# Mixture-of-experts stage, one expert a token: the third and fourth tile's weights are asked for behind the reads of those tiles' rows

## The chip, the cores and the metric

The kernel runs on one core of a Trainium2 chip. The metric is the device time of one execution in microseconds (us), lower is better. Before the change the median of three runs is 1821.74 us (1820.25 to 1822.46).

## What is computed

Twelve sublayers work on 2048 tokens of 128 numbers each. The change is in the code of the tenth and the twelfth, which are the same mixture of eight experts with one expert a token (each time added with a factor of one half):

```python
def _L3_ffn_ref(hidden_states, Wr, br, W1, b1, W2, b2, W3, b3):   # D = 128, E = 8
    x = hidden_states.reshape(-1, d)
    expert_mask = jax.nn.one_hot(jnp.argmax(x @ Wr + br, axis=-1), num_experts, dtype=x.dtype)
    out = jnp.zeros_like(x)
    for e in range(num_experts):
        h = jax.nn.gelu(x @ W1[e] + b1[e], approximate=False)    # 128 -> 512
        h = jax.nn.gelu(h @ W2[e] + b2[e], approximate=False)    # 512 -> 256
        y = h @ W3[e] + b3[e]                                    # 256 -> 128
        out = out + expert_mask[:, e:e + 1] * y
    return out.reshape(b, s, d)
...
x = x + 0.5 * _L3_ffn_ref(_layernorm(x, axis=-1), L3_ffn_Wr, ...)
x = x + _L3_attn_ref(_layernorm(x, axis=-1), ...)
x = x + 0.5 * _L3_ffn_ref(_layernorm(x, axis=-1), L3_ffn_Wr, ...)
```

## The kernel before, in words

Every engine runs one program that is written out by hand, in order; semaphores tie them together. There is no scheduler: what stands first in an engine's program is done first there. Twelve stages follow each other with a barrier between them, and the function `l3_ffn` makes two of them (stage numbers n = 9 and n = 11; the first lies between about 1277 and 1410 us of the profile, the second from 1700 us to the end).

Such a stage sorts the tokens by expert and then works through `NTL` = 15 tiles of 256 token slots, each tile with the weights of one expert.

- **Sorting.** DVE works out each token's expert, the expert of each tile (`te`) and each token's place (`slot`). POOL then scatters the token rows by place into the DRAM tensor `sorted` with 16 indirect DMAs (L2036), one behind the other; the semaphore `sorted_in` tells of the landing of all of them.
- **Rows of a tile.** The tiles 0 and 1 (`EARLY` = 2) don't wait for the scatter: PE gathers their rows with one-hot matrices that DVE makes (L1983 makes them, L1850 and L1851 multiply). From tile 2 on, SP reads the tile's rows `g` back from `sorted` (`load_g`, L2071) and PE transposes them (L187). The `g` of the tiles 0 and 1 is read too, but only for the row numbers in it, which POOL needs to scatter the tile's result (L2042).
- **Weights of a tile.** `load_w(i)` on SP reads the expert's number into a register and issues five DMAs (L2059 to L2063: W1 256 KB, W2 512 KB, W3 128 KB, two biases 3 KB and 64 KB; 963 KB together). Four sets of buffers `wb[i % 4]` take turns, so that the first four tiles need no buffer to come free.
- **Work of a tile.** ACT rounds the rows (`xxh`, L1914) and then the weights (`w1h` L1903, `w2h` L1906, behind the landing of all five DMAs of the tile), DVE makes the remainders (`xxl`, `w1l`, `w2l`: L1988 to L1993), PE multiplies (`up`: L95 to L97), ACT applies gelu, DVE splits again (L2002, L2004), PE multiplies (`down`, then `last` L1882), DVE adds the bias (`y`, L2011), and POOL scatters `y` into `token_y`.

The order of the tiles' steps on PE, ACT and DVE is one list, `steps`:

```python
steps = [("fetch", 0), ("fetch", 1), ("up", 0), ("up", 1), ("down", 0), ("down", 1), ("last", 0), ("fetch", 2), ("last", 1),
         ("up", 2), ("fetch", 3)]
for i in range(2, NTL):
    steps += [("down", i)] + [("up", i + 1)] * (i + 1 < NTL) + [("fetch", i + 2)] * (i + 2 < NTL) + [("last", i)]
```

In `fetch(i)` for i >= 2, ACT first does `xxh` and then waits for the tile's weights. On SP, `load_w(i)` for i >= 4 waits until tile i - 4 has used its buffers, and `load_g(i)` for i >= 5 waits until the result rows of tile i - 5 have landed.

Of the kernel before, what the change touches and what calls it, by code (L numbers as in the profile page):

```python
# [99 lines left out]
def build(nc, ins, out):  # L100
    ctx = ExitStack()
    with ctx:
# [194 lines left out]
        def finish_sp(q, m, c):  # L297
            if m == LAST:
                q.wait_ge(*xsum.at(m, c))
                q.e.dma_start(o_dram[:, 4 * c:4 * c + 4, :], x[:, 4 * c:4 * c + 4, :]).then_inc(*out_done.land())  # L300
# [1494 lines left out]
        def l3_ffn(n, pre, prepare):  # L1795
            m = n + 1
            NTL, EARLY, RING = 15, 2, len(y_land)
# [249 lines left out]
            def sp(q):  # L2047
                e = q.e

                def load_w(i):  # L2050
                    u, v, w, bc, b3 = wb[i % 4]
                    if i >= 4:
                        q.wait_ge(*l3_y.at(n, i - 4, 0))
                        q.wait_ge(*w_set.at(n, i - 4, 2))
                    q.wait_ge(*l3_te.at(n))
                    ex = bass.ds(0 if q.counting else e.value_load(te[0:1, i:i + 1].bitcast(I32), min_val=0, max_val=7), 1)
                    one = lambda name: ins[name][ex]
                    done = ex_load[i % 4]
                    e.dma_start(u, one("L3_ffn_W1").rearrange("a p n -> (a p) n")).then_inc(*done.land(n, i))  # L2059
                    e.dma_start(v, one("L3_ffn_W2").rearrange("a (k p) n -> (a p) k n", p=128)).then_inc(*done.land(n, i))  # L2060
                    e.dma_start(w, one("L3_ffn_W3").rearrange("a (k p) n -> (a p) k n", p=128)).then_inc(*done.land(n, i))
                    e.dma_start(bc, one("b12c").rearrange("a p n -> (a p) n")).then_inc(*done.land(n, i))
                    e.dma_start(b3, one("L3_ffn_b3").to_broadcast([128, 128])).then_inc(*done.land(n, i))  # L2063

                def load_g(i):
                    if i >= EARLY + 3:
                        q.wait_ge(*dispatched.at(n, i - 3))
                    if i >= RING:
                        q.wait_ge(*y_land[i % RING].at(n, i - RING))
                    q.wait_ge(*sorted_in.at(n))  # L2070
                    e.dma_start(gr[i % RING], G2[i]).then_inc(*(ids_in.land(n) if i < EARLY else g_load[i % 3].land(n, i)))  # L2071

                for i in range(4):
                    load_w(i)
                load_g(EARLY)
                load_g(EARLY + 1)
                for i in range(EARLY):
                    load_g(i)
                for i in range(NTL):
                    if EARLY + 2 <= i + 4 < NTL:  # L2080
                        load_g(i + 4)
                    if i + 4 < NTL:
                        load_w(i + 4)
                nxt.sp(q)
                for i in range(NTL - RING, NTL):
                    q.wait_ge(*y_land[i % RING].at(n, i))
                for c in range(CHUNKS):
                    e.dma_start(yg[:, 4 * c:4 * c + 4, :],
                                Yd[0:2048].rearrange("(t p) n -> p t n", p=128)[:, 4 * c:4 * c + 4, :]).then_inc(*y_back[c].land(n))
                for c in range(CHUNKS):  # L2090
                    finish_sp(q, m, c)
                nxt.late(q)

            def free(q, what):
                if what != "logits" and what >= 2:
                    q.wait_ge(*xt_set.at(m, what - 2))

            stage = Stage(pe, act, dve, pool, sp, {0: 4, 1: 5, 2: 4, 3: 5, "logits": 6}, free)
            return stage, nxt

# [882 lines left out]
```

## Time and profile before

| | us |
|---|---|
| median of three runs (lowest, highest) | 1821.74 (1820.25, 1822.46) |
| the profiled execution, first to last instruction | 1838.0 |
| PE busy in it | 1561.2 (85%) |
| DVE busy | 1242.3 (68%) |
| ACT busy | 1021.8 (56%) |
| POOL busy | 580.2 (32%) |
| mean granted TensorE clock | 0.901 of full speed |

The profiled execution is one execution by itself, recorded by the hardware profiler; no other time than its span is known of it. In the rows below, times are us from its first instruction, except where ns is written. The matmuls of a tile are pipelined, and their ends are modelled. A timeline row has start, duration, engine, line, operation, output<-inputs, shape; in brackets how long the engine had been idle before it, and what ended that.

### The profile page before, as it was taken

What the parts mean: (1) busy time and instruction counts of PE and PEld (TensorE: products, weight loads), DVE (VectorE), ACT (ScalarE), POOL (GpSimd) and SP (SyncE); (2) the same over time, 40 slices, a digit from 0 to 9 for tenths busy, and PEclk for the clock granted to TensorE, in tenths of its full rate; (3) what the DMA queues carried; (4) which work ended last, traced back from release to release, by engine and by line L of the source; (5) the groups of instructions that cost most, each with busy time, mean ns of one, the idle gap of its engine ahead of it and who ended that gap; (6) DMA issues with size and microseconds to landing.
All of it is one profiled execution on the core that took longest, in us unless ns stands there. A gap on an engine that the chain in (4) does not pass through costs nothing. (4 is left out here: it accounts for less than half of the span.)

```text
span 1838.0 us, 25642 instructions
## 1 busy us (share of the span) xinstructions
PE 1561.2 (85%) x9076; PEld 1073.3 (58%) x9076; DVE 1242.3 (68%) x2913; ACT 1021.8 (56%) x1842; POOL 580.2 (32%) x600
## 2 busy tenths in 40 slices
PE   4998699998799699849989966996796799996596
PEld 3777233333577578637879965985695222224586
DVE  5688689884688744473435956595685788883686
ACT  2653378786455355345537732763474378884274
POOL 3675200001377200023026725672434100002333
PEclk9999689999799799879989977996897699998698
DMA  3121634300221310010000000000663823300465
GB/s 110 47 70 31 115 42 53 53 1 1 76 72 39 113 44 1 0 44 4 1 1 11 1 1 0 2 1 14 163 193 93 180 35 52 52 1 1 129 199 151
DMA packets 99510, 101.07 MB, mean 55 GB/s; under 512 B 22960, under 2 KB 82904, under 8 KB 99097
## 3 DMA queue, kind: packets, MB, share of 16 engines
q1 hardware_dynamic: 96439, 93.39, 21.4%
q0 software_dynamic: 2944, 6.05, 0.9%
q8 instruction: 72, 1.18, 0.3%
q14 instruction: 55, 0.45, 0.1%
HBM read 87.60 MB, written 15.78 MB: 56 GB/s over the span
## 5 line engine op out<-in xcount | busy, mean ns | idle before, releaser
L2597 DVE TENSOR_REDUCE mx<-bank 128x1 f32<-128x512 f32 (+1 forms) x512 | 317.9, 679 | 62.4 <-PE bank L2382 62.1
L2530 ACT ACTIVATE e<-bank 128x512 f32<-128x512 f32 x512 | 267.1, 602 | 60.6 <-PE bank L2412 59.9
L2412 PE MATMUL bank<-qq,kk 99*128 99x512 bf16 (+1 forms) x512 | 164.0, 396 | 5.3 <-ACT e L2530 5.3
L1541 POOL TENSOR_TENSOR midl<-mid,midh 128x512 fp32r<-128x512 f32 (+1 forms) x96 | 125.9, 1318 | 78.4 <-ACT midh L1461 78.3
L2663 POOL TENSOR_TENSOR osb<-ot,rc 128x128 f32<-128x128 f32 x32 | 13.0, 407 | 422.8 <-DVE rc L2622 422.8
L2412 PEld LDWEIGHTS bank<-qq,kk 99*128 99x128 bf16 (+1 forms) x512 | 39.8, 98 | 161.9 <-ACT e L2530 136.6
L1046 DVE TENSOR_TENSOR hl<-q,hh 128x512 fp32r<-128x512 f32 x64 | 44.8, 700 | 125.9 <-ACT hh L1016 104.0
L95 PE MATMUL bank<-wdh,midh 128*128 128x256 f32 (+1 forms) x384 | 113.3, 295 | 9.7 <-DVE x L1525 9.7
L221 POOL TENSOR_SCALAR rs<-mv 128x4 f32<-128x4 f32 x48 | 11.4, 238 | 336.1 <-DVE mv L208 335.1
L96 PE MATMUL bank<-wdl,midh 128*128 128x256 f32 (+1 forms) x384 | 110.8, 289 | 0.0
L97 PE MATMUL bank<-wdh,midl 128*128 128x256 f32 (+1 forms) x384 | 110.6, 288 | 0.0
L187 PE MATMUL bank<-cf,xn 128*128 128x128 f32 x192 | 42.4, 366 | 76.2 <-DVE xn L240 46.9
L2042 POOL DMA_INDIRECT token_y<-y,g x60 | 61.5, 1025 | 135.1 <-DVE y L2011 124.4
L2382 PE MATMUL bank<-qq,kk 72*128 72x512 bf16 x256 | 89.9, 413 | 15.2 <-DVE mx L2597 7.7
L2382 PE MATMUL bank<-kk,qq 72*128 72x512 bf16 x256 | 93.4, 421 | 9.8 <-DMA kk<-scratch 7.3
L1456 ACT ACTIVATE mid<-bank,bu 128x512 f32<-128x512 f32 (+1 forms) x96 | 65.9, 687 | 64.2 <-PE bank L97 59.1
L97 PE MATMUL bank<-hh,h_l 128*128 128x512 f32 x256 | 99.6, 389 | 0.0
L2513 ACT CAST qq<-bank 3x512 bf16<-3x512 f32 (+1 forms) x128 | 74.0, 578 | 45.1 <-PE bank L2389 41.1
L613 ACT ACTIVATE q<-bank 128x512 f32<-128x512 f32 x96 | 57.3, 597 | 65.6 <-PE bank L97 64.0
L1525 DVE SCALAR_TENSOR_TENSOR x<-ysb,gate,x 128x128 f32<-128x128 f32 x176 | 89.6, 583 | 0.1
L261 ACT COPY xT<-bank 128x512 f32<-128x512 f32 x44 | 25.4, 583 | 115.0 <-PE bank L187 115.0
L712 DVE TENSOR_TENSOR q<-q,bank 128x512 f32<-128x512 f32 x96 | 63.7, 683 | 34.0 <-ACT q L613 33.0
(404 smaller groups left out, 4584.7 us busy)
## 6 DMA issues: line engine op xcount, KB each, us to landing
w<-in_L_ffn_W SPq DMA_DIRECT2D x30, 512.0 KB
w<-in_L_ffn_W SPq DMA_DIRECT2D x30, 256.0 KB
qq<-scratch SPq DMA_DIRECT2D x18, 384.0 KB
w<-in_L_ffn_w_kernel SPq DMA_DIRECT2D x16, 344.0 KB
w<-in_L_ffn_w_kernel SPq DMA_DIRECT2D x16, 320.0 KB
wo<-in_L_ffn_wo_kernel SPq DMA_DIRECT2D x16, 320.0 KB
sorted<-in_unsorted SPq DMA_DIRECT2D x2, 1935.0 KB, 11.0
g<-sorted SPq DMA_DIRECT2D x30, 129.0 KB, 2.6
```

The lines of the kernel that those rows point to most:

```text
L95: e.matmul(o, l[0], r[0], start=start, stop=False)
L96: e.matmul(o, l[0], r[1], start=False, stop=False)
L97: return e.matmul(o, l[1], r[0], start=False, stop=stop)
L712: e.tensor_tensor(v, v, up_bank(i, f)[1] if f < 5 else up_bank(i, f)[0][64:112, :], ALU.mult).then_inc(*mul_set.tick(n, i, f))
L1456: e.activation(z, bank[up_at[i, f] % 3][0:fn, :], ACT.Silu, bias=bu[0:fn, i % 4, f:f + 1]).then_inc(*gelu_set.tick(n, i, f))
L1525: e.scalar_tensor_tensor(x[:, t, :], y[:, h * 128:h * 128 + 128], gate[:, t, 2 * g + h:2 * g + h + 1], x[:, t, :], ALU.mult, ALU.add).then ...
L1541: e.tensor_tensor(l[0:fn, o], mid[i % 2][0:fn, o], h[0:fn, o].bitcast(F32), ALU.subtract).then_inc(*l2_m_lo.tick(n, i, f))
L2382: e.matmul(p, l[:, qt * 128:(qt + 1) * 128], r, start=True, stop=True).then_inc(*at_a.tick(n, t, u, j))
L2412: e.matmul(b_bank(t, u, j), keys(kk[0:K], t, b)[:, k * 128:(k + 1) * 128], queries(qq[0:K], t, b), start=True, stop=True).then_inc(*at_b.t ...
L2513: e.copy(queries(pieces[(t // 4) % 2][0][96:K], t, b), i_).then_inc(*at_mrow.tick(n, t, b))
L2530: e.activation(er[u][:, j * 512:(j + 1) * 512], b_bank(t, u, j), ACT.Exp, bias=0.0, scale=scale).then_inc(*at_e.tick(n, t, u, j))
L2597: e.tensor_reduce(mxa[t % 3][:, o:o + nkb], bank[place_a["a", t, u, j]].rearrange("p (k n) -> p k n", k=nkb), X, ALU.max).then_inc(*at_max ...
```

## The change

SP's program at the start of such a stage is put in another order. Before, it asks for the weights of the tiles 0 to 3, then for the rows `g` of the tiles 2 and 3, then for those of 0 and 1. Afterwards it asks for the weights of the tiles 0 and 1, then for the rows and the weights of tile 2, then for both of tile 3, then for the rows of 0 and 1. Nothing else is touched.

```diff
-                for i in range(4):
+                for i in range(EARLY):
                     load_w(i)
-                load_g(EARLY)
-                load_g(EARLY + 1)
+                for i in range(EARLY, EARLY + 2):
+                    load_g(i)
+                    load_w(i)
                 for i in range(EARLY):
                     load_g(i)
                 for i in range(NTL):
```

The pieces of the difference on SP in stage n = 9, which stage n = 11 repeats (`g_414` and `g_415` are the rows of the tiles 2 and 3, `g_412` and `g_413` those of 0 and 1; `b_375`, `b_380` and `b_385` are the last DMAs of the weights of the tiles 1, 2 and 3; TENSOR_LOAD reads the next tile's expert):

```order
 L2063 DMA b_375<-in_L_ffn_b 128x128
+L2071 DMA g_414<-sorted 128x2x129
 L2056 TENSOR_LOAD te_401
...
 L2063 DMA b_380<-in_L_ffn_b 128x128
+L2071 DMA g_415<-sorted 128x2x129
 L2056 TENSOR_LOAD te_401
...
 L2063 DMA b_385<-in_L_ffn_b 128x128
-L2071 DMA g_414<-sorted 128x2x129
-L2071 DMA g_415<-sorted 128x2x129
 L2071 DMA g_412<-sorted 128x2x129
 L2071 DMA g_413<-sorted 128x2x129
```

The two reads of rows moved up, and with the first of them SP's wait for `sorted_in`, which stood behind four tiles' weights and now stands behind two. These are the instructions of the changed program about that wait:

```order
L2071 DMA g_414<-sorted 128x2x129 [waits sorted_in]
L2056 TENSOR_LOAD te_401
L2056 ISA x2
L2059 ISA
L2059 DMA w_376<-in_L_ffn_W 128x512
```

The first weight DMA of tile 2 (`w_376`), and all that follows it on SP, is now issued after the scatter has landed. The order on PE, ACT, DVE and POOL is the same as before.

## Rows read from the trace of the kernel before

**Rows 1.** The page's head.

```profile
span 1838.0 us, 25642 instructions
```

**Rows 2.** The chain that ended last, stage n = 9: start, us, what.

```profile
1296.50 11.91 another core or an unknown queue
1308.43 0.38 ACT xxh L1914
...
1319.43 0.23 PE bank L187 x2
1319.68 0.37 ACT xxh L1914
1320.06 0.53 ACT w1h L1903
```

**Rows 3.** Timeline of PE in stage n = 9: the last gathering matmul of tile 1.

```profile
1294.95 0.28 PE L1851 MATMUL bank<-hot,xT0r 128*128 128x256 f32 x1
```

**Rows 4.** Timelines of ACT, DVE and PE in stage n = 11.

```profile
1711.99 0.62 ACT L1903 CAST w1h<-w 128x512 fp32r<-128x512 f32 x1 [11.50 <-DMA b<-in_L_ffn_b]
1727.93 0.37 ACT L1914 CAST xxh<-bank 128x256 fp32r<-128x256 f32 x1 [14.36 <-remote]
...
1712.48 5.08 DVE L1983 TENSOR_SCALAR hot<-cf,here 128x256 fp32r<-128x256 f32 x16
...
1742.50 0.38 PE L187 MATMUL bank<-cf,g 128*128 128x128 f32 x2
```

**Rows 5.** Table by 2 us: busy us of each engine (count), PEclk, DMA share, GB/s.

```profile
1308.00:1310.00 2.00, 0.09 (x1) 0.09 (x1) 1.17 (x3) 1.48 (x4) 0.00 (x0) 0.50 0.31 77
1314.00:1316.00 2.00, 2.00 (x21) 2.00 (x20) 1.90 (x7) 1.14 (x4) 0.00 (x0) 1.00 0.00 0
...
1722.00:1724.00 2.00, 0.45 (x2) 0.29 (x1) 0.00 (x0) 0.00 (x0) 1.67 (x2) 0.50 0.20 66
```

**Rows 6.** Timeline of POOL: last scatters into `sorted` in both stages, first into `token_y`.

```profile
1305.47 0.96 POOL L2036 DMA_INDIRECT sorted<-xn,slot  x1 [0.30 <-issue]
1320.72 1.41 POOL L2042 DMA_INDIRECT token_y<-y,g  x1 [14.30 <-DVE y L2011]
...
1727.08 0.96 POOL L2036 DMA_INDIRECT sorted<-xn,slot  x1 [0.30 <-issue]
```

**Rows 7.** Timeline of SP's DMA issues.

```profile
1283.12 0.35 SPq L2059 DMA_DIRECT2D w<-in_L_ffn_W  x1
...
1308.19 2.44 SPq L2071 DMA_DIRECT2D g<-sorted  x5
...
1326.32 0.38 SPq L2071 DMA_DIRECT2D g<-sorted  x1
1327.52 0.34 SPq L2059 DMA_DIRECT2D w<-in_L_ffn_W  x1
...
1330.12 0.35 SPq L2063 DMA_DIRECT2D b<-in_L_ffn_b  x1
1330.57 0.39 SPq L2071 DMA_DIRECT2D g<-sorted  x1
...
1706.00 0.38 SPq L2059 DMA_DIRECT2D w<-in_L_ffn_W  x1
```

**Rows 8.** All 30 reads of `g`: from issue to landing.

```profile
DMA to landing us min/median/max: 2.3/2.6/2.8
```

**Rows 9.** Timeline of ACT in stage n = 9: `w1h` of tiles 0, 2, 3, 4, 5.

```profile
1289.87 0.62 ACT L1903 CAST w1h<-w 128x512 fp32r<-128x512 f32 x1 [12.59 <-issue]
...
1319.95 0.62 ACT L1903 CAST w1h<-w 128x512 fp32r<-128x512 f32 x1
1324.43 0.63 ACT L1903 CAST w1h<-w 128x512 fp32r<-128x512 f32 x1
1330.21 0.63 ACT L1903 CAST w1h<-w 128x512 fp32r<-128x512 f32 x1
1336.15 0.64 ACT L1903 CAST w1h<-w 128x512 fp32r<-128x512 f32 x1
```

## The prediction, made before the changed kernel ran

> **What bounds the stage now.** I read the page's head first: the profiled execution takes 1838.0 us [rows 1], 16.3 us more than the median of the runs, which don't record a trace. Any sum made from this profile has to say where those 16.3 us lie. The chain of waits shows the place in stage n = 9: 11.91 us for which it names no releaser, ahead of `xxh` of tile 1 [rows 2]. The reader should hold that against the timeline of PE: the matmul for which this `xxh` waits is the last one of the gather, and it began at 1294.95 us with a duration of 0.28 [rows 3]. Its rows were there at 1295.2; ACT learned of it at 1308.4. Stage n = 11 repeats this: ACT idles 14.36 us ahead of `xxh` of tile 0, again with no releaser in the profile [rows 4]. In the table by 2 us the engines stand almost still meanwhile: 2 matmuls in 1722 to 1724 us, while the DMA engines are busy for 0.20 only [rows 5]. I call this **the standstill**. Whether it exists in an execution that isn't recorded decides the sign of this change.
>
> What would the stage do without it? In n = 9, `xxh` of tile 1 could start at 1296.5, where the unnamed piece of the chain begins. From it to the transposes of tile 2 the chain needs 1319.43 - 1308.43 = 11.0 us [rows 2], so PE would be ready for tile 2 at 1307.5. The rows of tile 2 are asked for at 1308.19, when the scatter has landed [rows 7], and land 2.6 us later [rows 8]: at 1310.8. So the transposes start at 1310.8 instead of 1319.43, and the standstill costs 8.6 us. In n = 11 the last scatter is issued at 1727.08 and ends at 1728.04; with the 1.76 us that n = 9 shows between that point (1305.47 + 0.96) and the first read [rows 6, 7], `sorted_in` is there at 1729.8 and the rows of tile 2 at 1732.4. DVE is free of the one-hot matrices at 1717.56 (1712.48 + 5.08); from `xxh` of tile 0 to the transposes of tile 2 pass 1742.50 - 1727.93 = 14.6 us [rows 4], so PE would be ready by about 1732.1, before the rows. The standstill costs 1742.50 - 1732.4 = 10.1 us there. Together 18.7 us, and 1838.0 - 18.7 = 1819.3, which lies 2.4 us below the median: a plausible remainder for what lies around the first and last instruction and for other differences between executions. The difference between the profile and the runs is thus explained in full if the runs have no standstill, and not at all if they have it.
>
> **The change, part by part**, in times from S, the moment at which `sorted_in` is complete, and for runs without the standstill.
>
> *Removed:* two tiles' weights (2 x 963 KB) from the time of the scatter. That is worth nothing I can find. The scatter is paced by POOL's issue, 0.96 + 0.30 us each [rows 6], and S follows its last issue by 1.76 us in a stretch where the weights have landed already; I take S as unchanged (bounds: 0 to 0.5 us earlier, the spread between the fastest and the slowest read of `g` [rows 8]). The weights of the tiles 0 and 1 stand in front of everything in both kernels.
>
> *Moved in front, the rows of tile 2:* a tile's weights and the next row read take SP 3.05 us [rows 7], so that without the standstill four tiles from 1283.12 on are issued by about 1295.5 and have landed by 1302, well before S = 1308.2. The read goes out at S in both kernels. No gain.
>
> *Moved behind, the weights of tile 2:* before, they lie there at S, and `w1h` of tile 2 starts when the rows are there: 2.6 us for the read [rows 8], and 1320.06 - 1319.43 = 0.63 us from the transposes to `w1h` [rows 2], together S + 3.2. Afterwards SP issues the rows at S, and the first weight DMA 1.20 us later (1326.32 to 1327.52) [rows 7]. From the first weight DMA of a tile to `w1h` that waits for all five, n = 11 shows 1706.00 to 1711.99 = 5.99 us [rows 4, 7]; n = 9 shows 1283.12 to 1289.87 = 6.75 [rows 7, 9]. The lower bound is the time until the fifth DMA is issued, 1327.52 to 1330.12 = 2.60, and the 2.6 us of a small read: 5.2 [rows 7, 8]. I take 6.0, as the weights of tile 2 come into an idle queue like those in n = 11. So `w1h` of tile 2 starts at S + 7.2, **4.0 us later** (3.2 to 4.75). What hides it? Nothing: in both kernels PE has finished the tiles 0 and 1 by S in n = 9 and by the landing of the rows in n = 11, and all that follows on ACT, DVE and PE needs tile 2.
>
> The Trainium skill, page "DMA: Bandwidth & Descriptors", section "Anatomy of one DMA — SWDGE (gpsimd) path", has a fit for one DMA on POOL's path, some 2.0 us plus the bytes at 436 GB/s. For 963 KB that would be an estimate of 4.2 us instead of the 5.99 measured here; the loss at tile 2 would be 2.2 us a stage, and the sum about 1826. The measurement decides.
>
> *Tile 3:* the rows go out 3.05 us after the first weight DMA (1327.52 to 1330.57) [rows 7], at S + 4.25, the first weights at S + 5.45, and they land at S + 11.45. `w1h` of tile 3 follows that of tile 2 by 1324.43 - 1319.95 = 4.48 us [rows 9], so is due at S + 11.7. Just in time, no further loss.
>
> *Behind them on SP:* the rows of 0, 1 and 4 follow at about S + 8.5, 9.0 and 9.5 (five reads take 2.44 us), the weights of tile 4 at S + 10.7; they land at S + 16.7 and are due at S + 7.2 + 4.48 + 5.78 = S + 17.5 [rows 7, 9]. But POOL needs the row numbers of tile 0 to scatter its result, and they now land at S + 11.6 instead of S + 4. From that scatter to the read of the rows of tile 5, which waits for its landing, pass 1326.32 - 1320.72 = 5.60 us [rows 6, 7]: S + 17.2. The weights of tile 5 stand behind it on SP: first issue S + 18.4, landed S + 24.4. They are due 5.94 us after those of tile 4 [rows 9], at S + 23.4. **Another 1.0 us** (0 to 1.75). For tile 6 the queue has caught up by the same count, since each later tile costs SP some 3.05 + 1.20 us and the engines 5.8 [rows 7, 9].
>
> *TensorE's clock:* the engine now idles about 7 us ahead of tile 2 instead of 3. After such a pause the granted clock is 0.50 (1.2 GHz) in 1308 to 1310 us and 1.00 (2.4 GHz) again in 1314 to 1316 [rows 5]. I take nothing for it, since the matmuls of tile 2 lie beside DVE's splitting, and 1.0 us a stage as the upper bound.
>
> **The sum.** 5.0 us a stage, twice: 10.0 us. Against the profile's own time without the standstill: 1819.3 + 10.0 = 1829.3, and with the 2.4 us by which the median lies above it, 1831.7. Bounds of this case: 2 x 3.2 = 6.4 and 2 x (4.75 + 1.75 + 1.0) = 15 us, so 1828 to 1836.5.
>
> **Rivals.**
>
> *The standstill is real and comes from the scatter, so nothing changes.* For it: it lasts to the scatter's end in both stages (`xxh` at 1308.43 against the read at 1308.19), and the weights' queue is nearly empty in 1722 to 1724 us [rows 2, 5, 7]. Then `xxh` of tile 1 starts at S in both kernels, the transposes of tile 2 at S + 11.0, and the weights at S + 7.2 are hidden. About 1821.7. Against it: the 16.3 us would then be unexplained.
>
> *The standstill is real and comes from the weights, so the change is faster.* This is the case on the other side. For it: both standstills start while the weights of 3.9 MB are on their way. With half of them gone, the engines run through, and `w1h` of tile 2 starts at S + 7.2 = 1315.4 instead of 1320.06, and in n = 11 at 1737.0 instead of 1742.50 + 0.63 = 1743.1: 4.7 + 6.1 us gained, less 1.0 a stage for tile 5, is 8.8 us, or 1813. It decides as soon as the standstill in the runs costs more than 5 us a stage. Against it: the steady tiles later in the stage load a tile's weights every 5.8 us without any standstill.
>
> On what the recording does to the engines the Trainium skill says two things, in its page "NOTIFIC — the notification-queue block": by "7.1 Overflow: three behaviours, one of which stalls the engine" the recording path pushes back on the engines inside rather than lose a record, so it can hold one up; by "10. Constraints, capacities, measured rates" a record costs the engine that makes it no cycles. By the first the runs would have no standstill and the sum stands at 1831.7; by the second they would have it, and one of these two rivals holds, 1822 or 1813. The 16.3 us between profile and runs agree with the first.
>
> **How the numbers follow.** No standstill in the runs: 0.68, 1831.7 us (own range 1828 to 1836.5). Real, from the scatter: 0.13, 1821.7. Real, from the weights: 0.19, 1813. The range takes in the first two: 1819.5 to 1836.5. A change of under 0.2% (3.6 us) is about what can't be told from none. Slower 0.67, same 0.15 (the second case, and mixtures), faster 0.18.
>
> **What would show it.** In a profile of the changed kernel, the first weight DMA of tile 2 about 1.2 us behind the first read of `g`, and `w1h` of tile 2 some 7.2 us behind that read, with ACT waiting for a DMA ahead of it where before it had waited for PE. The recorded execution can show a gain all the same, if the standstill is shorter in it; then it and the runs go opposite ways, which would be the clearest sign for my reading. The weights of tile 5 would be the next that ACT waits for. I am wrong if the runs have the standstill (the runs then follow the profile), or if `w1h` of tile 2 follows the read by under 4 us.

## The result, and the profile after

The changed kernel is slower: 1827.64 and 1830.00 us, against a median of 1821.53 before (1820.25 to 1822.46); ratio 1.0043, 95% interval 1.0026 to 1.0059. Two more runs (2274.18 and 2039.73 us), at a granted clock of 0.64 and 0.72 over the whole execution, are left out. In a later group of runs the same kernel took 1828.81 us (1824.3 to 1830.47) against 1820.76; ratio 1.0036, interval 1.0023 to 1.0049. By these two ratios the change costs 7.8 and 6.6 us; forecast were 10.0, and a time of 1831.7.

The page's heads come first: that of the changed kernel, then that of the kernel before in a new recorded execution, to which the comparisons of traces below go.

```profile
span 1828.2 us, 25642 instructions
```

```profile
span 1816.3 us, 25642 instructions
```

These two executions took 1830.0 and 1818.1 us, each 1.8 us more than its span. The span of 1838.0 [rows 1] was an exception of that one execution: the timed executions of the kernel before whose spans are on record (57) have spans of 1815.8 to 1822.5. The standstill that the prediction found in it [rows 2 to 4] is in none of the nine that were recorded later. The spans differ by 11.9 us, of which 5.0 are there already at the first scatter of stage n = 9 (1285.78 against 1280.82), when both kernels have issued the same. So spans can't be subtracted; I count from S, the first read of `g`, as the prediction did.

The timeline of SP's issues in the changed kernel, to be held against [rows 7]:

```profile
1309.79 0.38 SPq L2071 DMA_DIRECT2D g<-sorted  x1
1310.92 0.34 SPq L2059 DMA_DIRECT2D w<-in_L_ffn_W  x1
...
1313.11 0.35 SPq L2063 DMA_DIRECT2D b<-in_L_ffn_b  x1
1313.50 0.43 SPq L2071 DMA_DIRECT2D g<-sorted  x1
1314.67 0.34 SPq L2059 DMA_DIRECT2D w<-in_L_ffn_W  x1
...
1317.24 1.46 SPq L2071 DMA_DIRECT2D g<-sorted  x3
...
1325.53 0.38 SPq L2071 DMA_DIRECT2D g<-sorted  x1
1326.73 0.34 SPq L2059 DMA_DIRECT2D w<-in_L_ffn_W  x1
```

The first weight DMA of tile 2 goes out 1.13 us behind the first read. In the kernel before, all reads leave at S, and the weights of the tiles 2 and 3 stand in front of them (SP's timeline, new execution; the first two rows are their first DMAs):

```profile
1286.42 0.34 SPq L2059 DMA_DIRECT2D w<-in_L_ffn_W  x1
...
1289.87 0.34 SPq L2059 DMA_DIRECT2D w<-in_L_ffn_W  x1
...
1304.80 2.43 SPq L2071 DMA_DIRECT2D g<-sorted  x5
1308.05 0.36 SPq L2059 DMA_DIRECT2D w<-in_L_ffn_W  x1
...
1719.29 0.90 SPq L2071 DMA_DIRECT2D g<-sorted  x2
```

Now ACT, which answers to [rows 4, 9]: the changed kernel, `xxh` of tile 2, then `w1h` of the tiles 2, 3 and 4 in n = 9; in n = 11 `xxh` of tile 2 and `w1h` of the tiles 2, 3, 5 and 6.

```profile
1312.74 0.37 ACT L1914 CAST xxh<-bank 128x256 fp32r<-128x256 f32 x1 [5.15 <-PE bank L187]
1316.71 0.62 ACT L1903 CAST w1h<-w 128x512 fp32r<-128x512 f32 x1 [3.60 <-DMA b<-in_L_ffn_b]
...
1321.77 0.62 ACT L1903 CAST w1h<-w 128x512 fp32r<-128x512 f32 x1
...
1327.91 0.63 ACT L1903 CAST w1h<-w 128x512 fp32r<-128x512 f32 x1
...
1730.13 0.37 ACT L1914 CAST xxh<-bank 128x256 fp32r<-128x256 f32 x1 [3.57 <-PE bank L187]
1734.48 0.62 ACT L1903 CAST w1h<-w 128x512 fp32r<-128x512 f32 x1 [3.98 <-DMA b<-in_L_ffn_b]
...
1739.54 0.62 ACT L1903 CAST w1h<-w 128x512 fp32r<-128x512 f32 x1
...
1751.37 0.62 ACT L1903 CAST w1h<-w 128x512 fp32r<-128x512 f32 x1 [0.55 <-DMA b<-in_L_ffn_b]
...
1756.64 0.62 ACT L1903 CAST w1h<-w 128x512 fp32r<-128x512 f32 x1
```

The kernel before, new execution, the tiles 2 and 3 of both stages, and `w1h` of tile 4 in n = 9:

```profile
1307.80 0.37 ACT L1914 CAST xxh<-bank 128x256 fp32r<-128x256 f32 x1 [5.19 <-PE bank L187]
1308.07 0.62 ACT L1903 CAST w1h<-w 128x512 fp32r<-128x512 f32 x1
...
1313.10 0.63 ACT L1903 CAST w1h<-w 128x512 fp32r<-128x512 f32 x1
...
1318.42 0.63 ACT L1903 CAST w1h<-w 128x512 fp32r<-128x512 f32 x1
...
1722.10 0.37 ACT L1914 CAST xxh<-bank 128x256 fp32r<-128x256 f32 x1 [3.61 <-PE bank L187]
1722.37 0.62 ACT L1903 CAST w1h<-w 128x512 fp32r<-128x512 f32 x1
...
1726.86 0.63 ACT L1903 CAST w1h<-w 128x512 fp32r<-128x512 f32 x1
```

In both kernels ACT waits for the transposes (5.2 and 3.6 us), since the rows are only asked for at S. Before, `w1h` follows at once. Afterwards a second wait stands behind the first, 3.60 and 3.98 us, and a DMA of weights ends it. The chain of waits of the changed kernel runs through this place:

```profile
1307.44 2.34 DMA sorted<-xn,slot
1309.79 0.38 SPq L2071
...
1310.92 0.34 SPq L2059
...
1313.11 3.58 DMA b<-in_L_ffn_b
1316.71 0.63 ACT w1h L1903
```

From the last scatter to the read, over SP's issue of five DMAs (1310.92 to 1313.11) and the landing of the fifth, to `w1h`: nothing on PE or DVE lies between.

### The profile page after: what moved, and what is told of

Its sections match the earlier page's. It is cut to its first block and busy times, and to the rows that moved or that the text cites. A ratio compares the mean times of both kernels' runs of the same rounds, so it can differ in the third digit from the quotient of the medians.

```text
span 1828.2 us, 25642 instructions
## 1 busy us (share of the span) xinstructions
PE 1555.3 (85%) x9076; PEld 1066.7 (58%) x9076; DVE 1241.9 (68%) x2913; ACT 1021.9 (56%) x1842; POOL 592.9 (32%) x600
## 5 line engine op out<-in xcount | busy, mean ns | idle before, releaser
L1541 POOL TENSOR_TENSOR midl<-mid,midh 128x512 fp32r<-128x512 f32 (+1 forms) x96 | 137.2, 1441 | 68.1 <-ACT midh L1461 67.9
```

Of the source, the lines that this page charges most:

```text
L1541: e.tensor_tensor(l[0:fn, o], mid[i % 2][0:fn, o], h[0:fn, o].bitcast(F32), ALU.subtract).then_inc(*l2_m_lo.tick(n, i, f))
```

## The experiments

Each kernel was compared with the kernel before on the same chip, in two groups (median of before 1820.65 and 1820.76 us; the row "changed" is the comparison with 1821.53 above); differences in us are worked out from the ratios. The table counts from S in each recorded execution: the start of `w1h` of tile 2 and of the last tile, 14.

| kernel | n = 9: tile 2, tile 14 | n = 11: tile 2, tile 14 | median us, ratio (95%) |
|---|---|---|---|
| before again | 3.27, 73.94 | 3.08, 71.70 | 1822.29, 1.0008 (0.9999 to 1.0017) |
| changed | 6.92, 77.22 | 7.12, 75.77 | 1827.64 and 1830.00, 1.0043 (1.0026 to 1.0059) |
| changed again | 6.75, 76.60 | 6.79, 76.16 | 1828.81, 1.0036 (1.0023 to 1.0049) |
| n = 9 alone | 6.74, 77.10 | 3.43, 73.04 | 1826.65, 1.0031 (1.0019 to 1.0043) |
| n = 11 alone | 3.38, 73.32 | 6.63, 75.89 | 1824.87, 1.0021 (1.0012 to 1.0030) |
| tile 3's weights alone | 3.36, 72.82 | 3.21, 72.84 | 1821.61, 1.0005 (0.9996 to 1.0014) |
| all rows first | 8.79, 78.53 | 8.45, 78.04 | 1832.25, 1.0068 (1.0054 to 1.0082) |
| before, loop exchanged | 3.31, 75.04 | 3.08, 73.27 | 1824.33, 1.0018 (1.0007 to 1.0028) |
| changed, loop exchanged | 6.62, 78.86 | 6.82, 78.03 | 1832.34, 1.0063 (1.0048 to 1.0078) |

**The kernel before, recorded again**, without an edit.

> The kernel before, unchanged, for a second profile of it. Late-weights theory (the runs have no standstill, and the change costs what tile 2 waits for its weights): no unnamed wait ahead of xxh of tile 0 or 1; w1h of tile 2 starts 3.2 us behind the first read of g in both stages, with ACT waiting for PE's transposes and not for a DMA; span about 1820 us, time 1821.5. Standstill theory (it belongs to the program): the unnamed waits of 12 and 14 us are there again, span about 1838 us, although the timed runs come out at 1821.5.

The time of the recorded execution is 1818.1 us, the fastest of its eleven runs (up to 1823.97), with no standstill in either stage and `w1h` of tile 2 at S + 3.27 and 3.08. The sum's base holds. This also shows what the same kernel twice can differ by: 0.08%.

**The change in one stage alone.** The first of the two kernels keeps the new order in n = 9, the second in n = 11; the other stage has the old one.

```diff
-                for i in range(4):
-                    load_w(i)
-                load_g(EARLY)
-                load_g(EARLY + 1)
+                if n == 9:
+                    for i in range(EARLY):
+                        load_w(i)
+                    for i in range(EARLY, EARLY + 2):
+                        load_g(i)
+                        load_w(i)
+                else:
+                    for i in range(4):
+                        load_w(i)
+                    load_g(EARLY)
+                    load_g(EARLY + 1)
```

> The changed order in stage n = 9 alone, the order of before in n = 11. Late-weights theory: half of the loss, 3.5 to 5 us, so 1825 to 1826.5 us; in n = 9 w1h of tile 2 some 7 us behind the first read of g, in n = 11 some 3.2 us. Rival (the loss comes from one stage only, the last, where nothing follows that could take it up): no loss, 1821.5 us.

> The changed order in stage n = 11 alone. Late weights, each stage by itself: w1h of tile 2 at S + 7.1 in n = 11 and S + 3.2 in n = 9, and 3.5 to 4.5 us over the kernel before, ratio 1.0019 to 1.0025. Rival, the later tiles of n = 11, which wait for weights in the kernel before too, take up part of it: 1 to 2.5 us, ratio 1.0005 to 1.0014, which with the 5.7 us of the change in n = 9 alone would also add up to the whole.

Both cost by themselves: +5.6 us (3.5 to 7.8), by its median above the expected 3.5 to 5, and +3.8 us (2.2 to 5.5), as expected. The late tile is only where the new order is: S + 6.74 in n = 9 and 3.43 in n = 11, and the reverse in the other kernel. Their sum, 9.4 us, lies above the 6.6 to 7.8 of both together, but inside what the intervals allow, so that no interplay of the stages is shown. The rival of the first kernel, no loss from n = 9, falls. The rival for n = 11 (1 to 2.5 us, the rest taken up by the later tiles) isn't borne out: 3.8 lies above it, though the interval begins at 2.2, and tile 14 of that stage is 75.89 us behind S against 71.70 and 73.04 in the old order.

**Tile 3's weights alone behind the rows.** The weights of the tiles 0, 1 and 2 go out first, then the rows of 2 and 3, then tile 3's weights.

```diff
-                for i in range(4):
+                for i in range(EARLY + 1):
                     load_w(i)
                 load_g(EARLY)
                 load_g(EARLY + 1)
+                load_w(EARLY + 1)
```

> Tile 2's weights stay in front of the reads, only tile 3's stand behind the reads of the rows of the tiles 2 and 3. Late-weights theory: tile 3's weights are first asked for 1.7 us behind the first read and land 7.4 us behind it, and are due at 3.2 + 4.5 = 7.7 us, so nothing is lost at tile 3; the row numbers of tile 0 come later, which may cost 0 to 0.6 us a stage at tile 5: 1821.5 to 1823 us. Rival (any weights put behind the wait for the scatter cost about what the trip of one tile costs): some 4 us, 1825.5 us.

+0.9 us, interval -0.7 to 2.5: no loss that can be told from none. Both stages start tile 2 as before. The rival, some 4 us, lies outside the interval. So half of the moved bytes cost nothing here that could be measured; what costs is that tile 2, the first that PE waits for, has its weights behind S. ACT's timeline of this kernel in n = 11, `xxh` and `w1h` of tile 5 and `w1h` of tile 6, does show the second term of the sum, the late weights of tile 5:

```profile
1741.84 0.37 ACT L1914 CAST xxh<-bank 128x256 fp32r<-128x256 f32 x1
1743.12 0.62 ACT L1903 CAST w1h<-w 128x512 fp32r<-128x512 f32 x1 [0.91 <-DMA b<-in_L_ffn_b]
...
1748.10 0.62 ACT L1903 CAST w1h<-w 128x512 fp32r<-128x512 f32 x1
```

A wait of 0.91 us: `w1h` of tile 5 is at S + 20.34, against 19.31 and 19.53 in the old order. At tile 6 it is given back, S + 25.32 against 25.23 and 25.33, and tile 14 is at S + 72.84, as in the old order (71.70 and 73.04).

**The suspected cost made larger: all four reads first**, and the weights of the tiles 2 and 3 behind them.

```diff
-                for i in range(4):
+                for i in range(EARLY):
                     load_w(i)
                 load_g(EARLY)
                 load_g(EARLY + 1)
                 for i in range(EARLY):
                     load_g(i)
+                for i in range(EARLY, EARLY + 2):
+                    load_w(i)
```

> All four reads of rows ahead of the weights of the tiles 2 and 3. Late-weights theory: the first weights of tile 2 are asked for three reads later than in the changed kernel, at 2.7 us behind the first read, and w1h of tile 2 starts 8.5 to 9 us behind it, 1.5 to 2 us later than in the changed kernel; against that tile 5's weights are no longer late. Loss against before 10 to 12 us, 1831.5 to 1833.5. Rival (the loss of the changed kernel comes from the late row numbers of the tiles 0 and 1, by way of POOL's scatter of their results and tile 5): those rows come early here, so the loss is gone, 1821.5 to 1823 us.

The first weight DMA leaves 2.67 us behind S instead of 1.13 (1308.51 against 1305.84), and `w1h` of tile 2 is 1.7 to 2.0 us later than in the changed kernel run again. ACT's timeline, tile 2 in n = 9 and `w1h` in n = 11:

```profile
1308.97 0.37 ACT L1914 CAST xxh<-bank 128x256 fp32r<-128x256 f32 x1 [5.39 <-PE bank L187]
1314.63 0.62 ACT L1903 CAST w1h<-w 128x512 fp32r<-128x512 f32 x1 [5.29 <-DMA b<-in_L_ffn_b]
...
1734.62 0.62 ACT L1903 CAST w1h<-w 128x512 fp32r<-128x512 f32 x1 [5.21 <-DMA b<-in_L_ffn_b]
```

The time goes up by 12.4 us (9.8 to 14.9), a little above the expected 10 to 12; the rival, no loss, falls. Tile 2's loss against the kernel before is (8.79 - 3.27) + (8.45 - 3.08) = 10.9 us. The loss grows with the delay of the weights, and row numbers that land earlier (those of the tiles 0 and 1 are now read at S) give no visible relief in the time.

**Weights ahead of rows in the steady loop.** If the weights of tile 5 are late because they stand behind a read that waits for a scatter, they can stand in front of it. The exchange was made in the kernel before and in the changed one.

```diff
                 for i in range(NTL):
-                    if EARLY + 2 <= i + 4 < NTL:
-                        load_g(i + 4)
                     if i + 4 < NTL:
                         load_w(i + 4)
+                    if EARLY + 2 <= i + 4 < NTL:
+                        load_g(i + 4)
```

> The kernel before, with the two lines of the steady loop on SP exchanged: the weights of tile i + 4 go out ahead of its rows, and no longer behind the read's wait for the landed result of tile i - 1. If ACT's short waits for weights late in n = 11 (0.82 and 1.12 us in the kernel before) come from that wait and lie on the path: 1 to 2 us faster, 1819 to 1820 on the clock of the earlier runs, ratio 0.9989 to 0.9995, and no wait of ACT for a DMA of weights from tile 5 on. Rival, they come from the buffers that come free (or PE has slack there): within 0.5 us. Rival on the other side, the rows are late instead and PE waits for them: slower by up to 2 us.

> The changed order in both stages with the same exchange in the steady loop: takes away what I had costed at 1.0 us a stage, tile 5's weights behind the read that waits for tile 0's scattered result. If that term is real: no wait of ACT for weights at tile 5, and 1 to 2 us faster than the changed kernel, 5 to 7 over the kernel before. If the loss lies at tile 2 alone: as the changed kernel, 7 to 8.5 over the kernel before.

Both got slower, +3.3 us (1.3 to 5.1) over the kernel before and +4.9 over the changed one run beside it (1.0063 - 1.0036). `load_w(i + 4)` waits for tile i's result, and now the rows stand behind that wait. The list of waits in n = 9 names who pays, PE. Columns: who waits for whom, us in total, times, longest. First with the exchange, then the kernel before:

```profile
PE bank L187 <- DMA g<-sorted: 7.1, 4, 4.1
```

```profile
PE bank L187 <- DMA g<-sorted: 4.1, 1, 4.1
```

The one wait of 4.1 us is tile 2's, at S, in both; the exchange adds three more, 3.0 us (in n = 11 2.7 us become 4.8). ACT, in return, waits for no weights behind tile 1 in the exchanged kernel before, and for none behind tile 2 in the changed kernel with the exchange. So SP's order there decides only which of the two comes late, and rows are the dearer ones here. For the kernel before this is the rival on the other side, by its median dearer than the 2 us set for it. For the changed kernel both expectations were misses: it lost 11.5 us to the kernel before, not 5 to 7 or 7 to 8.5.

**The changed kernel, run again** with the last three:

> The changed order in both stages, unchanged, timed beside the kernel before on one chip. Late weights (tile 2 waits some 3.7 us longer in n = 9 and 4.0 in n = 11, and nothing later gives it back): 7 to 8.5 us over the kernel before, ratio 1.004 to 1.0047. Rival, part of the loss belonged to the executions measured first: under 5 us, ratio under 1.0027.

+6.6 us (4.2 to 8.9): a little under the expected 7 to 8.5, above the rival's bound by its median, while the interval reaches below it.

## Why the prediction was right, step by step

**The base: the runs have no standstill.** Right in what it was used for. The medians of the kernel before, 1820.65 to 1822.29, less the 1.8 us between span and time, are spans of 1818.9 to 1820.5; the prediction had worked out 1819.3, and most of the 2.4 us that it left as a remainder are these 1.8. The reason beneath, that recording makes the standstill, isn't shown, and recording alone does not make it: nine further executions were recorded and none has it, and the recorded ones (1818.1 and 1830.0 us among them) are themselves among the timed runs, which the prediction had taken as not recorded. The two rules of the Trainium skill that the prediction quoted (page "NOTIFIC — the notification-queue block", sections 7.1 and 10) are not told apart by this. What held up ACT for 12 and 14 us in that one execution stays open; none of the runs brought it back.

**S unchanged.** From the first scatter to S pass 23.98 and 23.10 us before, 24.01 and 22.73 after. Taking 1.9 MB out of the way of the scatter gains 0 to 0.4 us, as bounded (0 to 0.5).

**Rows moved in front, no gain.** `xxh` of tile 2 follows S by 3.00 and 2.81 us before, by 2.95 and 2.77 after.

**Tile 2's weights, 4.0 us a stage.** This is the loss. `w1h` at S + 6.92 and 7.12 (forecast 7.2), before at S + 3.27 and 3.08 (forecast 3.2): 3.65 and 4.04 us; with the changed kernel's second execution 3.48 and 3.71. From the first weight DMA to `w1h` the four stages of these two executions took 5.61 to 5.99 us where I had taken 6.0 from an idle queue. The 4.2 us by the fit of the Trainium skill's page "DMA: Bandwidth & Descriptors" (section "Anatomy of one DMA — SWDGE (gpsimd) path"), which is for POOL's path, would have put `w1h` at S + 1.13 + 4.2 = 5.3, an estimate; the trace does not agree.

**Tile 3, just in time.** S + 11.98 and 12.18, without a wait (forecast 11.7).

**Tile 5's weights, 1.0 us a stage: the step that was mis-sized.** The late row numbers are there. POOL's timeline in n = 9, first scatter into `token_y`, waits for them:

```profile
1321.40 0.96 POOL L2042 DMA_INDIRECT token_y<-y,g  x1 [13.00 <-DMA g<-sorted]
```

That is S + 11.61 (forecast 11.6, [rows 6] for before). The read of tile 5's rows follows at S + 15.74 and, in n = 11, S + 17.42 (forecast 17.2). The wait for the weights that was to come of it stands only in n = 11: 0.55 us, and 0.39 and 0.86 in the other two executions with the new order there. In n = 9 ACT waits for no weights at tile 5 in any execution with the new order.

`w1h` of tile 5 is at S + 23.92 and 24.01, 4.36 and 4.70 us behind the kernel before and so 0.7 us a stage further than tile 2. In n = 9 these 0.7 us are not tile 5's: the lag is 4.50 us at tile 4 already (S + 18.12 against 13.62), and the reading for that is the clock, below. In n = 11 the lag is 4.17 us at tile 4, 4.70 at tile 5 and 4.05 at tile 6, which is tile 2's 4.04 again: the wait for tile 5's weights is given back at the next tile.

At tile 14 the lag is 3.28 and 4.07 us. Over all executions in the table with unexchanged loops and one of the two orders in a stage, tile 14 lies at S + 73.63 in n = 9 (mean of 2) and 72.37 in n = 11 (2) in the old order, and at 76.97 (3) and 75.94 (3) in the new one: 3.3 + 3.6 = 6.9 us, which is the time measured (6.6 to 7.8). In n = 9 the lag is still 4.24 us at tile 8; behind it ACT waits for weights for 1.80 us (0.24 + 1.56) in the kernel before and 1.74 where only n = 11 is changed, but for 0, 0.53 and 0.63 us in the three executions with the new order. That about 1 us is given back in this way is argued, not shown. In the sum, 2 x 1.0 us fall away, and up to 0.5 a stage at tile 2.

**TensorE's clock, taken as 0: the other step that was mis-sized.** The table by 2 us, changed kernel, n = 9 (columns as in [rows 5]):

```profile
1310.00:1312.00 2.00, 0.00 (x0) 0.00 (x0) 0.00 (x0) 0.00 (x0) 0.00 (x0) 0.53 0.27 69
...
1316.00:1318.00 2.00, 0.00 (x0) 0.00 (x0) 0.64 (x1) 1.29 (x2) 0.00 (x0) 0.50 0.88 293
1318.00:1320.00 2.00, 1.89 (x9) 1.89 (x10) 1.75 (x4) 0.89 (x3) 0.00 (x0) 0.50 1.02 300
1320.00:1322.00 2.00, 2.00 (x11) 2.00 (x11) 1.90 (x7) 1.67 (x5) 0.60 (x1) 0.50 1.02 255
1322.00:1324.00 2.00, 2.00 (x12) 2.00 (x12) 1.97 (x5) 1.34 (x2) 1.39 (x3) 0.56 1.05 329
1324.00:1326.00 2.00, 2.00 (x20) 2.00 (x19) 0.61 (x1) 1.09 (x3) 1.70 (x2) 1.00 0.28 90
```

The kernel before, new execution, n = 9:

```profile
1310.00:1312.00 2.00, 2.00 (x12) 2.00 (x10) 1.97 (x5) 1.09 (x3) 1.42 (x2) 0.50 1.04 323
1312.00:1314.00 2.00, 1.95 (x14) 1.56 (x13) 1.90 (x7) 1.85 (x5) 1.66 (x2) 0.94 0.59 182
```

In the changed kernel the granted clock stays at 0.50 (1.2 GHz) until about 1323.8, 7.1 us behind `w1h` of tile 2 and halfway into that tile's `down`, whose matmuls take 0.41 us each up to there and 0.28 afterwards. In the kernel before it rises at about 1312.2, 4.2 us behind `w1h`, when `up` is nearly done. From `w1h` of tile 2 to that of tile 3 pass 5.06 us after and 5.03 before, but from there to tile 4's 6.14 against 5.32, and no DMA ends a wait of ACT in between. The other executions with the new order in n = 9 show 6.14 to 6.26, those with tile 2's weights in front of S 5.25 to 5.50. I read these 0.8 us as the clock's; no run sets the clock by itself. The delay alone doesn't decide it: with all rows first the clock rises 5.1 us behind `w1h`, and the passage is 5.29.

In n = 11 the kernel before has 0.50 in 1722 to 1724 us only, 0.69 in the next 2 us and then 1.00, and from `w1h` of tile 2 to that of tile 3 pass 4.49 us against 5.06. I read this 0.6 us as the clock's too: the kernel before with the loop exchanged, whose clock is at 0.55 and 0.60 in 1728 to 1732 us behind an unchanged tile 2, takes 5.05 there as well. Of it 0.4 us are given back by tile 4. Both amounts lie inside the bound of 1.0 a stage.

**The rivals.** Both needed the standstill in the runs, and fall with it. The one on the other side, 1813 us, also needed the scatter or the engines to be held up by the weights; only one execution ever shows the engines held up, and by what stays open.

## What to carry to other kernels

What is asked for behind a wait is late by that wait: on an engine that issues in order, as SP does here, put transfers that need nothing ahead of a read that needs something, and check for the first consumer behind the wait, since the next ones can have more slack (tile 3's weights could be moved at no cost that could be measured). Look at the granted clock, too, when a stage's first work comes later: here the stretch at half clock grew with it in both stages. Before pricing a gap in a profile, compare its execution's time with the runs; a gap that only one execution has is no lever. Where two streams share a queue and each waits for something else, exchanging them moves the wait to the other: price both before choosing.

## What the runs showed of the hardware that was not expected

A kernel that is unchanged had one recorded execution in which the engines stood almost still for 12 and 14 us [rows 2, 4] and a later one without, 1838.0 against 1816.3 us of span. POOL's issue of an indirect scatter, 0.96 us [rows 6], took 1.07 to 1.96 us for six of the sixteen behind the first in n = 9, both in the changed kernel (1296.23 to 1304.79 us) and in the new execution of the kernel before (1291.28 to 1299.76); in the execution with the standstill it did so once, and from the first scatter to S passed 23.05 us instead of 24.01 and 23.98. What stretches it isn't shown. The granted clock stayed at half for 7.1 us behind `w1h` of tile 2 in one order of SP's program, 4.2 in the other and 5.1 with all rows first (n = 9); what decides the moment of its rise stays open.
